# Mixing stage rewritten: row statistics by tile, two VectorE passes, projection beside splitting, choices carried over

## What was changed

The mixing function is written anew, with the same products and the same stores. The row sums and the ScalarE pass of squares about the mean are replaced by `bn_stats` for each tile, and `bn_aggr`; the two averages over the partitions then go over one mean and one spread for each partition. The normalization with the residual was two passes over halves and an addition shared with GpSimd; now it is, for each tile, `shift` (subtract the mean, multiply by gamma) and `middle` (multiply by the inverse deviation, add x), both on VectorE. GpSimd also gives its half of the feature scaling to VectorE, and the scaling to unit length goes from VectorE to ScalarE. All eight projections of the next image stand between the eight turns of this image. The column sums are taken tile by tile behind `middle`. Choices of tiles 3 to 7 are carried into the next round. Every engine has an explicit order for a round.

```diff
-                        dve.scalar_tensor_tensor(y[:, tiles, :], y[:, tiles, :], mean_c,
-                                                 gam_r[:].unsqueeze(1).to_broadcast([P, NT // 2, C]),
-                                                 ALU.subtract, ALU.mult).then_inc(y_scaled, 1)
-                    dve.wait_ge(y_scaled, 2 * b + 2)
-                    dve.wait_ge(x_beta, 2 * b + 2)
-                    dve.tensor_tensor(x_tok[:, NT // 2:NT, :], x_tok[:, NT // 2:NT, :], y[:, NT // 2:NT, :], ALU.add
-                                      ).then_inc(mid_high, 1)
...
-                    pool.tensor_tensor(x_tok[:, 0:NT // 2, :], x_tok[:, 0:NT // 2, :], y[:, 0:NT // 2, :], ALU.add
-                                       ).then_inc(mid_low, 1)
-                if s == 6:
-
-                    pool.wait_ge(grstd_done, b + 1)
-                    for t in range(1, NT, 2):
...
-                        act.activation(work[:, t, :], y[:, t, :], ACT.Square, bias=neg_c,
-                                       accum_out=ysq[:, t:t + 1]).then_inc(squared, 1)
...
-                        dve.tensor_scalar(work[:, t, :], y[:, t, :], nrec[:, t:t + 1], None, ALU.mult
-                                          ).then_inc(unit, 1)
...
+            def scale(c, tiles):
+                for t in tiles if inside(c) else ():
+                    act.wait_ge(nrec_done, c + 1)
+                    act.activation(work[:, t, :], y[:, t, :], ACT.Copy, scale=nrec[:, t:t + 1]).then_inc(unit, 1)
...
+            def stats(c, t):
+                if inside(c):
+                    dve.wait_ge(y_done, c * NT + t + 1)
+                    dve.bn_stats(bn[:, t, :], y[:, t, :]).then_inc(bn_done, 1)
...
+            def shift(c, t):
+                if inside(c):
+                    dve.scalar_tensor_tensor(y[:, t, :], y[:, t, :], mean_c, gam[:], ALU.subtract, ALU.mult
+                                             ).then_inc(y_scaled, 1)
+
+            def middle(c, t):
+                if inside(c):
+                    dve.wait_ge(y_scaled, c * NT + t + 1)
+                    dve.wait_ge(x_beta, c * NT // 2 + t // 2 + 1)
+                    dve.scalar_tensor_tensor(x_tok[:, t, :], y[:, t, :], rstd_c, x_tok[:, t, :], ALU.mult, ALU.add
+                                             ).then_inc(mid_done, 1)
...
+            for b in ROUNDS:
+                c = b + 1
+                project(c, 0)
+                turn_hot(b - 1, 3)
+                project(c, 1)
+                turn(b, 0)
+                turn_hot(b - 1, 4)
+                turn(b, 1)
+                turn(b, 2)
+                project(c, 2)
+                turn(b, 3)
+                project(c, 3)
+                turn(b, 4)
+                project(c, 4)
+                turn(b, 5)
+                turn_hot(b - 1, 5)
+                turn(b, 6)
+                project(c, 5)
+                turn(b, 7)
+                project(c, 6)
+                project(c, 7)
+                similar(b, 0, 0)
+                similar(b, 0, 1)
+                mean(c)
+                similar(b, 1, 0)
+                similar(b, 1, 1)
+                variance(c)
+                similar(b, 2, 0)
+                turn_hot(b - 1, 6)
+                similar(b, 2, 1)
+                for t in range(3):
+                    column_sum(c, t)
...
```

More of the change, by code:

```diff
@@ L719, in mixing_phase @@
         oh_out = sb("oh_out", [P, 2, NT, P], F32R)
-        total, mean_c, sq_c, var_c, std_c, rstd_c, neg_c = (col[:, i:i + 1] for i in range(7))
+        mean_c, dev_c, spread_c, var_c, std_c, rstd_c = (col[:, i:i + 1] for i in range(6))
         prod = psum("prod", [P, 2, 2, HALF])
@@ L775, in per_group, with grouped, inside @@
             return v.unsqueeze(2).to_broadcast([P, NG, GROUP])
[L777 to L794, removed]
+        def grouped(tile):
+            return tile.rearrange("p (g c) -> p g c", c=GROUP)
+        def inside(b):
+            return 0 <= b < B
+        ROUNDS = range(-1, B + 1)
         @block.sync
@@ L798, in _, with load_o, load_x, hot @@
             att = attended.rearrange("g i d -> (g i d)").rearrange("(r n) -> r n", n=N)
[L799 to L802, removed]
+            def load_o(b):
+                sp.dma_start(o_l[:].bitcast(F32), att[bass.ds(b * C, C), :].rearrange("(k p) n -> p k n", p=P)
+                             ).then_inc(o_loaded, 16)
+            def load_x(b):
+                sp.dma_start(x_tok[:], x[bass.ds(b * N, N), :].rearrange("(t p) c -> p t c", p=P)).then_inc(x_loaded, 16)
+            def hot(b, t):
+                if inside(b):
+                    sp.wait_ge(hot_out, 1 + b * NT + t + 1)
+                    sp.dma_start(chosen[bass.ds(b * N, N), t * P:(t + 1) * P].rearrange("(j p) n -> p j n", p=P),
+                                 oh_out[:, t % 2].bitcast(F32)).then_inc(hot_stored[t % 2], 16)
+            def next_o(c):
+                if inside(c) and inside(c + 1):
+                    sp.wait_ge(prod_full, c * NT + NT)
+                    load_o(c + 1)
+            def store_mid(c):
+                if inside(c):
+                    sp.wait_ge(mid_done, c * NT + NT)
+                    sp.dma_start(x_mid[bass.ds(c * N, N), :].rearrange("(t p) c -> p t c", p=P), x_tok[:]
+                                 ).then_inc(mid_stored, 16)
+            def next_x(c):
+                if inside(c) and inside(c + 1):
+                    sp.wait_ge(mid_stored, c * 16 + 16)
+                    sp.wait_ge(centred, c * NT + NT)
+                    load_x(c + 1)
+            def store_features(c):
+                if inside(c):
+                    sp.wait_ge(feat_done, c * NT + NT)
+                    sp.dma_start(feat_rows[bass.ds(c * N, N), :].rearrange("(t p) c -> p t c", p=P), y[:]
+                                 ).then_inc(feat_stored, 16)
             load_o(0)
@@ L809, in _ @@
             load_x(0)
-            sp.sem_inc(feat_stored, 16)
-            for h in hot_stored:
[L812 to L855, removed]
@@ L856, in _ @@
-            sp.wait_ge(feat_stored, 16 + 16 * B)
-            for h in hot_stored:
-                sp.wait_ge(h, 16 + 16 * B * NT // 2)
+            for b in ROUNDS:
+                c = b + 1
+                for t in range(3, 6):
+                    hot(b - 1, t)
+                next_o(c)
+                hot(b - 1, 6)
+                hot(b - 1, 7)
+                store_mid(c)
+                next_x(c)
+                hot(b, 0)
+                store_features(c)
+                hot(b, 1)
+                hot(b, 2)
@@ L860, in _ @@
+            sp.wait_ge(mid_stored, 16 * B)
+            sp.wait_ge(feat_stored, 16 * B)
+            for h in hot_stored:
+                sp.wait_ge(h, 16 * B * NT // 2)
         @block.gpsimd
@@ new lines, in add_beta, with rank @@
+            def add_beta(c):
+                if inside(c):
+                    pool.wait_ge(x_loaded, c * 16 + 16)
+                    for q in range(NT // 2):
+                        tiles = slice(2 * q, 2 * q + 2)
+                        pool.tensor_tensor(x_tok[:, tiles, :], x_tok[:, tiles, :],
+                                           bet[:].unsqueeze(1).to_broadcast([P, 2, C]), ALU.add).then_inc(x_beta, 1)
+            def rank(b, t):
+                if inside(b):
+                    n = b * NT + t
+                    pool.wait_ge(eq_done, n + 1)
+                    if n >= 2:
+                        pool.wait_ge(hot_done, n - 1)
+                    pool.tensor_tensor(ranked[:, t % 2, :].rearrange("p (t m) -> p t m", m=M),
+                                       equal[:, t % 2, :].rearrange("p (t m) -> p t m", m=M),
+                                       ranks, ALU.mult).then_inc(rank_done, 1)
@@ L914, in _ @@
             pool.wait_ge(c_loaded, 16 * 5)
-            pipeline(pool, similar, stage, lambda b, inside: None)
+            for b in ROUNDS:
+                c = b + 1
+                add_beta(c)
+                rank(b, 0)
+                rank(b, 1)
+                for k in range(KC):
+                    low_part(c + 1, k)
+                    rank(b, 2 + k)
+                rank(b, 6)
+                rank(b, 7)
         @block.scalar
@@ L957, in turn, with turned_high @@
-            def turn(b, inside):
-                if inside:
-                    hot(b - 1, NT - 1)
-                for g in range(2 * KC):
+                if inside(b):
+                    n = b * NT + t
+                    if n >= 2:
+                        act.wait_ge(hot_stored[t % 2], n // 2 * 16)
+                    act.wait_ge(hot_turned, n + 1)
+                    act.activation(oh_out[:, t % 2], oh_ps[:], ACT.Copy).then_inc(hot_out, 1)
+            def turned_high(b, g):
+                if inside(b):
@@ L965, in turn, with deviation, square, group_deviation @@
                                    scale=diag[:, g // 2:g // 2 + 1]).then_inc(high_done, 1)
+            def deviation(c):
+                if inside(c):
```

(302 more changed lines are left out.)

237 lines of the change are left out of this document (63 added, 174 removed).

## What the kernel has to compute

```python
# layer 0, after the attention of one image:
y = einsum('bhwa,am->bhwm', out, w_out) + b_out
mean = jnp.mean(y, axis=(1, 2, 3)); var = jnp.var(y, axis=(1, 2, 3))
x = x + (y - mean) * rsqrt(var + 1e-3) * gamma + beta
# layer 1 starts:
local_feat = _gn(x)
norm = feat / jnp.maximum(jnp.linalg.norm(feat, axis=-1), 1e-12)
A = jnp.einsum('bnc,cc,bcm->bnm', norm, W, swapaxes(norm, 1, 2))
top_A = jnp.argmax(A.reshape(b, n, 32, 32), axis=-1)
# top_feat gathers local_feat by top_A; then a depthwise convolution,
# LayerNorm, leaky ReLU, mean over windows, and the residual
```

## Baseline

| what | value |
|---|---|
| time, median of 3 runs (lowest to highest) | 5442.14 us (5441.42 to 5450.29) |
| profiled execution: its time, its span | 5438.83 us, 5436.8 us |
| granted TensorE clock, mean | 0.963 |
| busy: TensorE, VectorE, ScalarE, GpSimd | 88%, 83%, 66%, 46% |
| mixing: first and last scaling of unit rows | at 2175.3 and 3059.4 us |

### Its profile

How to read it: one execution, slowest core, us unless ns; L and a number is a source line. 1 busy time by engine, 2 the same in 40 slices (tenths; PEclk the granted TensorE clock), 3 DMA queues, 4 the chain that set the end, 5 groups by cost and what they waited for, 6 DMA issues and landing times. The chain is left out here.

```text
span 5436.8 us, 74771 instructions
## 1 busy us (share of the span) xinstructions
PE 4807.7 (88%) x23424; PEld 3596.0 (66%) x23424; DVE 4498.9 (83%) x7803; ACT 3603.2 (66%) x7666; POOL 2525.4 (46%) x1665
## 2 busy tenths in 40 slices
PE   7999899999999995777777779888898989898987
PEld 6888788888888883555555545555555555565555
DVE  4333599999999994776677889999999999999998
ACT  3333488888888883332222368888888888888887
POOL 1000000000000003333444358898989898989897
PEclk9999999999999997888888889999999999999999
DMA  5665433333333332322222244444444444444443
GB/s 186 209 213 196 145 94 94 94 94 94 94 94 94 94 94 103 101 93 93 93 93 96 94 127 133 145 142 145 141 148 138 145 140 149 138 148 138 148 138 123
DMA packets 471609, 684.66 MB, mean 126 GB/s; under 512 B 99889, under 2 KB 230961, under 8 KB 471218
## 3 DMA queue, kind: packets, MB, share of 16 engines
q1 hardware_dynamic: 471218, 679.89, 40.6%
HBM read 478.43 MB, written 201.33 MB: 125 GB/s over the span
## 5 line engine op out<-in xcount | busy, mean ns | idle before, releaser
L1623 PE MATMUL p_bank<-p_g_h,p_win 128*128 128x512 f32 (+1 forms) x3328 | 1421.5, 427 | 96.1 <-DVE p_total L1533 84.0
L1623 PE MATMUL p_bank<-p_g_l,p_win 128*128 128x512 f32 (+1 forms) x3328 | 1320.2, 397 | 0.0
L1362 POOL TENSOR_TENSOR p_total<-p_total,p_bent 128x512 f32<-128x512 f32 x800 | 1145.5, 1441 | 212.8 <-ACT p_bent L1427 212.8
L1623 PEld LDWEIGHTS p_bank<-p_g_h,p_win 128*128 128x128 f32 (+1 forms) x3328 | 632.4, 190 | 463.6 <-issue 278.7
L1352 POOL TENSOR_TENSOR p_g_l<-p_full,p_g_h 128x512 fp32r<-128x512 f32 (+1 forms) x416 | 709.9, 1707 | 91.1 <-ACT p_g_h L1394 78.2
L613 DVE TENSOR_REDUCE p_nmax<-p_score 128x1 f32<-128x1024 f32 x512 | 625.1, 1221 | 121.1 <-PE p_score L492 121.1
L430 POOL TENSOR_TENSOR p_res<-p_folded,p_rinv 128x256 f32<-128x256 f32 x128 | 78.4, 613 | 1386.0 <-DVE p_rinv L633 1385.1
L580 ACT ACTIVATE p_e_h<-p_turned 128x512 fp32r<-128x512 f32 x1024 | 556.4, 597 | 232.1 <-PE p_turned L504 231.7
L1623 PEld LDWEIGHTS p_bank<-p_g_l,p_win 128*128 128x128 f32 (+1 forms) x3328 | 635.5, 191 | 100.7
L620 DVE TENSOR_TENSOR p_e_l<-p_turned,p_e_h 128x512 fp32r<-128x512 f32 x1024 | 655.3, 681 | 10.2 <-ACT p_e_h L580 1.7
L570 ACT ACTIVATE p_expd<-p_score,p_nmax 128x1024 f32<-128x1024 f32 x512 | 574.5, 1122 | 10.6 <-DVE p_nmax L613 10.6
(11 more groups left out here) (194 smaller groups left out, 8386.4 us busy)
## 6 DMA issues: line engine op xcount, KB each, us to landing
p_win<-chosen SPq DMA_DIRECT2D x416, 256.0 KB, 2.8
p_win<-chosen SPq DMA_DIRECT2D x416, 192.0 KB, 3.1
p_f_win<-feat_rows SPq DMA_DIRECT2D x208, 256.0 KB, 3.7
p_f_win<-feat_rows SPq DMA_DIRECT2D x208, 192.0 KB, 4.1
p_x_tok<-in_x SPq DMA_DIRECT2D x16, 2048.0 KB, 10.9
qk_hi<-p_qk_out SPq DMA_DIRECT2D x64, 512.0 KB, 2.7
qk_lo<-p_qk_out SPq DMA_DIRECT2D x64, 512.0 KB, 3.6
v_split<-p_v_out SPq DMA_DIRECT2D x64, 512.0 KB, 3.2
```

The lines of the kernel that those rows point to most:

```text
L1362: pool.tensor_tensor(row, row, bent[:, g, j - 1, :], ALU.add).then_inc(pool_added, 1)
L1623: ins = pe.matmul(bank[:, g, j, :], win[rows, v % 2, c, t * P:(t + 1) * P], gg[rows, v % 2, c, :], start=c == 0 and part == 0, stop=c == 1 ...
```

## On the chip

Run time went down by 4.7%.

The changed kernel took 5188.1 us (median of 4 runs, 5186.4 to 5194.7), beside 5441.8 us before: a ratio of 0.9533, 95% interval 0.9521 to 0.9545.

What follows compares the result with a forecast made beforehand. Dependencies through in-order engines, not throughput, were taken to bind the mixing stage. A round falls 23 us to about 103, giving 160 us over seven rounds plus a few in the first: 5442 - 167 = 5275 us, range 5215 to 5355.

Steps and rivals of the forecast that it cites:

- Waits between engines in order bind the round, not throughput.: Mixing stage: dependencies through in-order engines bind it; VectorE's 37 us of waits a round shrink to about 8.
- eight rounds, so about 126 us: Mixing stage before the change: scalings starting from 2175.3 to 3059.4 us, read as eight rounds of about 126 us.
- VectorE's work grows by 7 us to 95 us, and that is the floor.: VectorE in a mixing round: loses 16.6 us, gains 23.4, so some 95 us of work becomes the floor.
- The feature tiles: VectorE in a mixing round: four feature tiles taken over from GpSimd add 5.3 us.
- the residual pass: VectorE's shift and middle by tile, estimated at 0.79 us a tile, add 12.6 us a round.
- Seven rounds and a few microseconds.: Mixing stage: 23 us less a round gives 160 us over seven overlapped rounds, a few more in the first.
- its 73%: TensorE's busy share over the mixing stretch, given as a sign that no engine is full there.
- Carried choices fill gaps: Mixing round: choices of the last tiles fill gaps, as part of the fall in waiting; no size of its own.
- projections run beside the splitting: Mixing round: projections beside the splitting cut waiting; VectorE's wait for projections was 13 us a round.
- column sums start with the first tile.: Mixing round: column sums no longer wait for whole-half passes, 6.5 us in one instruction.
- The strongest rival: VectorE's fixed order meets a late result each round, so its 7 us lengthen it: 5491 us; chance of slower 0.04.

## Afterwards

### Why the prediction had the direction right and the size wrong

The main cause of the outcome is the new order of a round, as a whole. Before, TensorE stood for VectorE 30.6 us in a round of 124.3, and VectorE was idle 33.8 us. After, they are idle 3.3 and 7.3 us in 89.5. With the rewritten passes alone in the old order the kernel gained 20 us, with the choices of the last two tiles carried into the next round alone 19, and with both 48, of the 254 that all of the change gains. The other roughly 200 us need the rest of the order: the projections ahead of and among the turns, more choices carried, and VectorE's work on the next image spread among its matches and choices.

- **"Waits between engines in order bind the round, not throughput."** Right. The prediction took VectorE's waits to shrink from 37 to 8 us a round. In whole rounds they went from 33.8 to 7.3. It placed the rest mostly in the splitting; what remained was spread: 2.6 us a round for projections, 1.2 for similarities, 1.0 for each of the two averages, and 0.8 in the splitting, for ScalarE.
- **The length of a round before, "eight rounds, so about 126 us".** From the first to the last scaling there are seven rounds and not eight, and the 126 us are a seventh; the whole rounds measured 124.3. This changed little.
- **"VectorE's work grows by 7 us to 95 us, and that is the floor."** This step failed. It fell by 8.3 us, from 90.5 to 82.2, so a round took 89.5 us instead of 103. The large passes were counted rightly; their durations were not right, because those of the kernel before held time in which VectorE stood behind GpSimd. A choice went from 1906 to 1208 ns with nothing changed in it but its place (5.6 us in a round of eight). The feature tiles, priced at 1.33 us each for eight, took 0.68 (5.2 us less). With the passes rewritten and the old order kept, VectorE's busy time stayed at 90.3 us; the fall came with the new order. Putting half of the feature tiles back on GpSimd left the time the same (5190.4 beside 5188.1 us) and VectorE's cost the same: 35.7 us for 28 tiles, 35.6 us for 56. One term went the other way: the residual pass, taken at 0.79 us, averaged 1.16 over all tiles, since some of them still meet GpSimd (two of eight took 2.60 and 2.83 us in one round, instead of 0.74). These three make about 8 of the 15 us between a rise of 7 and a fall of 8.3. Of the rest, a scaling of gamma (1.50 us) and eight reads of an accumulator (0.08 us each), which the change removes, were not counted, and a pass over 128x8 numbers went from 2.31 to 1.19 us. Passes that follow one another without a gap also overlap in the records (0.74 us long, one start every 0.66 us), so that summed durations overstate them.
- **"Seven rounds and a few microseconds."** Right: seven times 34.8 is 244 of 251.5 us.
- **TensorE was left out.** The prediction read its 73% as room. At the end of a round before, it stood 10.3 and 7.1 us for the last choices, and granted clock over a round was 0.87. With the stalls gone the clock is 1.00, and the same products keep TensorE busy for 86.2 instead of 93.7 us. That is 7.5 us a round of its own time which the sum had no term for; at the old clock TensorE's work alone would have been longer than the round of 89.5 us. TensorE, busy 86.2 of 89.5 us, and not VectorE, now stands closest to the round.
- **"Carried choices fill gaps", "projections run beside the splitting", "column sums start with the first tile."** The stalls are real, but in the old order removing one was not worth its length. With the choices put back to their own round's end the changed kernel gave back 99 us, with all but two projections put behind the turns 36 us, and with both 92 us: no more than the choices alone. The projections' 36 us came with a new stall of 3.1 us a round ahead of the first turn, for the last match, and a lower clock, and not with stalls inside the splitting. In the old order, carried choices took 18 us a round of TensorE's stall away, and 14.6 us of it came back as a wait for unit rows. With the passes rewritten in the old order, column sums by tile took 8 us a round away, and the wait ahead of the turned choices grew by 4, since ScalarE's copy of a turned choice now stood behind the scaling of unit rows.

The strongest rival, that VectorE's added work would lengthen each round, did not come: it rested on the same mis-sized term.

What stays open: how the about 200 us divide between the place of the projections, of the choices and of VectorE's passes. They share slack, so the losses from single removals don't add, and no run separates VectorE's passes from the rest of the order.

### What to carry to other kernels

Where two engines are each busy three quarters of a round and wait for each other by turns, a stall taken away can move to the next late result, as it mostly did here, so price the order of a round as a whole: by the larger busy time of the two, with TensorE's taken at the clock that it is granted without stalls (here 1.00). Before a duration goes into a sum, see whether it holds a wait: the same instruction at two lengths in one trace (here 2.15 and 1.22 us) can tell of a collision, and the shorter one is what it costs in a better place. Work with two SBUF inputs that went from VectorE to GpSimd at the same moment freed nothing here (28 tiles at 1.33 us, 56 at 0.71).

### What the runs showed of the hardware

- A choice on VectorE (two SBUF inputs) that met GpSimd's ranking was recorded as busy for the whole time that it stood: 2.15 us for a choice of 1.22 us, ending 1.08 us behind GpSimd's end. Alternating feature tiles took 1.33 us each on VectorE and 1.52 us on GpSimd.
- TensorE's granted clock was 0.87 over rounds with 30.6 us of stalls, 0.92 or less with the choices at the round's end, and 1.00 with 3.3 us of stalls. Right behind stalls of 10.3 and 7.1 us, the eight transposes of a choice took 1.03 us; in the rest of that round, with at most 1.4 us of idle time ahead of them, they took 0.61 or 0.62.
